# Routing and experts of a mixture layer in one stage, and the order of loads in an attention stage

## What was changed

In the mixture layer the two blocks become one. The norm's scratch tiles are released and taken again by the experts' tiles. In the last chunk's routing step TensorE issues the gate and up products of expert unit 0, and after the last mask has been copied those of unit 1, ahead of the shared expert's last down product. The mask has four buffers in place of two, ScalarE copies the last mask inside the last step, the second load of the spread mask is issued after the last mask's store (before: after that of chunk 4), and the seventeenth group of expert weights, which was loaded and split and never used, is left out. In the heads, the loads of `right` for head h + 2 come ahead of the store and the load for `scale` of head h, and VectorE computes the inverse sums of head h at the end of that head's tiles and no longer at the start of the next one's.

```diff
 # route_and_share, sync
-                    if c in (2, 4):
-                        for stored in mask_stored:
-                            sp.wait_ge(stored, 8 * c)
-                        spread_body(sp, c // 2 - 1)
+                    if c == 2:
+                        for stored in mask_stored[0:2]:
+                            sp.wait_ge(stored, 16)
+                        spread_body(sp, 0)
+                for stored in mask_stored[2:4]:
+                    sp.wait_ge(stored, 16)
+                spread_body(sp, 1)
                 for stored in mask_stored:
-                    sp.wait_ge(stored, 16 * CHUNKS // 2)
+                    sp.wait_ge(stored, 16 * CHUNKS // MASKS)
+                experts.sync(sp)
 # route_and_share, tensor
                     if not last:
                         turn_affinity(c + 1, 1 - j)
+                    if last:
+                        norm.wait_weights(pe, norm.early + PARTS)
+                        experts.unit_products(pe, 0, 0, 0, 0, 0)
...
                 each_chunk(step)
+                pe.wait_ge(mask_ready, CHUNKS)
+                experts.unit_products(pe, 0, 0, 0, 1, 1)
                 down_product(CHUNKS - 1, 1)
+                experts.tensor(pe, done=2)
 # route_and_share, scalar
                     act.activation(share[:, j, :], psum[:, GATE + j, :], ACT.Sigmoid).then_inc(share_ready, 1)
+                    if last:
+                        copy_mask(c, j)
...
-                copy_mask(CHUNKS - 1, 1)
+                for c in range(CHUNKS - 2, CHUNKS):
+                    norm.wait_low(act, c)
+                experts.scalar(act)
 # route_and_share, vector and gpsimd
-                leave(CHUNKS - 1, 1)
-                dve.wait_ge(added, CHUNKS)
+                experts.vector(dve, last_leave)
...
+                norm.wait_banks(pool)
+                experts.gpsimd(pool)
 # Experts, the walk of one unit
+    def unit_products(self, pe, group, pair, j, p, n):
...
+        after(pe, self.hidden_ready, n - 1)
+        for part, bank in ((0, self.GATE), (1, self.UP)):
+            last = product(pe, self.psum[:, bank + p % 2, :], ...)
+        last.then_inc(self.up_ready, 1)
+    # vector: after unit 1 comes first_units_done(), the last chunk's leave()
 # head_attention, sync
                 for h in range(COUNT):
+                    if h + 2 < COUNT:
+                        sp.wait_ge(scores_done, (h + 1) * TILES)
+                        load_head(sp, right, (0, 1), h + 2, right_loaded)
                     sp.wait_ge(inverse_ready, h + 1)
...
-                    if h + 2 < COUNT:
-                        sp.wait_ge(scores_done, (h + 1) * TILES)
-                        load_head(sp, right, (0, 1), h + 2, right_loaded)
 # head_attention, vector
-                    if s == 0 and h >= 1:
-                        invert(h - 1)
...
+                    if s == TILES - 2:
+                        invert(h)
                     if s == TILES - 2 and h >= 1:
                         u_lows(h - 1)
```

More of the change, by code:

```diff
@@ L143, in __init__ @@
     def __init__(self, sb, sem, tag, psum, consts, x, n_hi, n_lo, affine=None, keep=None,
-                 splits=(), late_splits=(), loads=(), copies=None, copied=None, x_dram=None):
+                 splits=(), late_splits=(), raws=None, loads=(), copies=None, copied=None, x_dram=None):
         self.early, splits = len(splits), [*splits, *late_splits]
@@ L164, in __init__ @@
         self.logs_taken = self.log_ready if keep is None else self.both_log_ready
-        self.raws = [sb(f"{tag}_raw{i}", [P, hi.shape[1]]) for i, (_, hi, _) in enumerate(splits)]
+        self.raws = raws or [sb(f"{tag}_raw{i}", [P, hi.shape[1]])[:, :] for i, (_, hi, _) in enumerate(splits)]
         self.raw_loaded = [sem(f"norm_raw_loaded{i}") for i in range(len(splits))]
@@ L196, in sync @@
         for raw, (source, _, _), arrived in zip(self.raws, self.splits, self.raw_loaded):
-            sp.dma_start(raw[:, :], source).then_inc(arrived, 16)
+            sp.dma_start(raw, source).then_inc(arrived, 16)
         for tile, source in self.loads:
@@ L296, in split @@
             pool.wait_ge(self.raw_loaded[i], 16)
-            pool.tensor_copy(hi, raw[:, :]).then_inc(self.split_high, 1)
+            pool.tensor_copy(hi, raw).then_inc(self.split_high, 1)
             pool.wait_ge(self.split_high, i + 1)
-            pool.tensor_tensor(lo, raw[:, :], f(hi), ALU.subtract).then_inc(self.split_low, 1)
+            pool.tensor_tensor(lo, raw, f(hi), ALU.subtract).then_inc(self.split_low, 1)
         for i in range(self.early):
@@ L333, in _, with route_and_share @@
                 norm.gpsimd(pool)
-def route_and_share(nc, tag, psum, consts, router, weights, n_hi, n_lo, mask_dram, x, spread_body, normalization):
+def route_and_share(nc, tag, psum, consts, router, weights, n_hi, n_lo, mask_dram, x, spread_body, mixture):
     identity = consts["identity"]
@@ L345, in route_and_share @@
         sb, sem = sb_in(ctx, nc), sems_in(ctx, nc, tag)
-        norm = normalization(sb, sem)
+        norm, experts = mixture(sb, sem)
         affinity = sb(f"{tag}_affinity", [P, 2, BANK])
@@ L352, in route_and_share @@
         routed = sb(f"{tag}_routed", [P, 2, 4, EXPERTS])
-        mask = sb(f"{tag}_mask", [EXPERTS, 2, BANK])
+        MASKS = 4
+        mask = sb(f"{tag}_mask", [EXPERTS, MASKS, BANK])
         share = sb(f"{tag}_share", [P, 2, BANK])
@@ L362, in route_and_share @@
         routed_ready, routed_turned, mask_ready = sem("routed"), sem("routed_turned"), sem("mask")
-        mask_stored = [sem("mask_stored_even"), sem("mask_stored_odd")]
+        mask_stored = [sem(f"mask_stored{i}") for i in range(MASKS)]
         up_ready, share_ready, silu_ready, hidden_ready = sem("up"), sem("share"), sem("silu"), sem("hidden")
@@ L418, in step @@
                         turn_affinity(c + 1, 1 - j)
-                    if not (isinstance(c, int) and c == 0):
+                    if last:
+                        norm.wait_weights(pe, norm.early + PARTS)
+                        experts.unit_products(pe, 0, 0, 0, 0, 0)
+                    if c > 0:
                         down_product(c - 1, 1 - j)
@@ L446, in copy_mask @@
                     act.wait_ge(routed_turned, c + 1)
-                    after(act, mask_stored[j], 16 * (c // 2))
-                    act.copy(mask[:, j, :], psum[0:EXPERTS, MASK, :]).then_inc(mask_ready, 1)
+                    after(act, mask_stored[c % MASKS], 16 * (c // MASKS))
+                    act.copy(mask[:, c % MASKS, :], psum[0:EXPERTS, MASK, :]).then_inc(mask_ready, 1)
                 def step(c, j, last):
@@ L511, in step, with last_leave @@
                                       ALU.mult).then_inc(hidden_ready, 1)
+                def last_leave():
+                    leave(CHUNKS - 1, 1)
+                    dve.wait_ge(added, CHUNKS)
                 norm.vector(dve)
                 each_chunk(step)
-                leave(CHUNKS - 1, 1)
-                dve.wait_ge(added, CHUNKS)
+                experts.vector(dve, last_leave)
             @block.gpsimd
@@ L525, in _ @@
                 each_chunk(step)
-def experts(nc, tag, psum, consts, dram, w_hi, w_lo, n_hi, n_lo, x, spread, spread_loaded, spread_body):
-    gate_dram, up_dram, down_dram = dram
+                norm.wait_banks(pool)
+                experts.gpsimd(pool)
+class Experts:
     PER = CHUNKS * GROUP
     GATE, UP, DOWN = 0, 2, 6
[L535 to L627, removed]
-                            act.wait_ge(up_ready, n + 1)
-                            act.activation(psum[:, GATE + p % 2, :], psum[:, GATE + p % 2, :], ACT.Silu).then_inc(silu_ready, 1)
-                            if not isinstance(n, int) or n > 0:
-                                high(n - 1, (p - 1) % GROUP)
-                walk(act, body)
-                high(GROUPS * PER - 1, GROUP - 1)
-            @block.vector
-            def _(dve):
-                def add(k, parity, pair, j):
-                    chunks = k * (2 * CHUNKS) + (parity * CHUNKS + pair * 2 + j)
-                    if isinstance(chunks, int) and chunks <= 0:
-                        return
-                    chunk = (pair * 2 + j - 1) % CHUNKS
-                    tokens = slice(chunk * BANK, (chunk + 1) * BANK)
-                    dve.wait_ge(down_done, chunks * GROUP)
-                    dve.tensor_tensor(x[:, tokens], x[:, tokens], psum[:, DOWN + (j + 1) % 2, :],
-                                      ALU.add).then_inc(added, 1)
-                def body(k, parity, pair):
-                    dve.wait_ge(spread_loaded[pair % 2], k * (32 * BODIES) + 32 * (parity * BODIES // 2 + pair // 2 + 1))
-                    for j in range(2):
-                        for p in range(GROUP):
-                            n = unit(k, parity, pair, j, p)
-                            dve.wait_ge(up_ready, n + 1)
-                            after(dve, hidden_ready, n - 1)
```

(164 more changed lines are left out.)

3 lines of the change are left out of this document (2 added, 1 removed).

## The computation

```python
x = x + 0.5 * ffn(layernorm(x)); x = x + attn(layernorm(x)); x = x + 0.5 * ffn(layernorm(x))   # then layer 1

def ffn(h):                                   # 64 experts of width 64, 8 chosen for each token
    affinity = sigmoid(h @ router_w)
    top_scores, top_idx = top_k(affinity, 8)
    top_w = top_scores / (sum(top_scores) + 1e-9)
    mask = sum over k of one_hot(top_idx) * top_w
    shared = (silu(h @ shared_gate_w) * (h @ shared_up_w)) @ shared_down_w
    act = silu(h @ expert_gate[e]) * (h @ expert_up[e])            # for every expert e
    return shared + sum over e of (act * mask[:, e]) @ expert_down[e]

def attn(h):                                  # y: the heads of h, 8 wide
    w = softmax(y @ y.T / sqrt(8));  return concat(w @ h for each head) @ weight
```

## Baseline

| what | value |
| --- | --- |
| time, median of 3 runs | 2703.54 us (2698.01 to 2705.41) |
| time of the profiled execution | 2697.12 us |
| its span | 2695.3 us |
| TensorE matmul busy | 2519.3 us, 93% |
| VectorE busy | 2166.5 us, 80% |
| ScalarE busy | 1826.3 us, 68% |
| GpSimd busy | 1213.5 us, 45% |
| mean DMA rate | 101 GB/s |

### One profiled run, no edit

The page is one execution under the profiler, slowest core; times in us unless marked ns, Lnnn a source line. Parts: engine busy times, 40 slices in busy tenths (PEclk is TensorE's granted clock), DMA queues, the critical chain, the costliest instruction groups (busy, mean ns, idle before and its releaser), DMA issues. The chain is left out here.

```text
span 2695.3 us, 34921 instructions
## 1 busy us (share of the span) xinstructions
PE 2519.3 (93%) x11075; PEld 1901.4 (71%) x11075; DVE 2166.5 (80%) x2872; ACT 1826.3 (68%) x3038; POOL 1213.5 (45%) x1258
## 2 busy tenths in 40 slices
PE   7899999996999999999999998899999999788888
PEld 4788888874666666666666665688888886567656
DVE  6677777776999999999989996777777776578665
ACT  4455555556888888888888985455555555657676
POOL 3566666664223323233223222366666664154401
PEclk9999999998999999999999998999999999888899
DMA  4566666645333333333333331566666660000001
GB/s 111 115 143 141 137 137 138 145 97 167 100 107 101 101 109 102 103 104 100 104 102 101 101 104 34 116 137 142 142 145 144 142 142 9 24 24 9 9 3 37
DMA packets 107384, 271.46 MB, mean 101 GB/s; under 512 B 30784, under 2 KB 35648, under 8 KB 107072
## 3 DMA queue, kind: packets, MB, share of 16 engines
q1 hardware_dynamic: 82192, 235.42, 35.1%
q0 software_dynamic: 24576, 33.62, 4.5%
q10 hardware_dynamic: 432, 0.20, 0.0%
HBM read 258.35 MB, written 10.76 MB: 100 GB/s over the span
## 5 line engine op out<-in xcount | busy, mean ns | idle before, releaser
L684 POOL TENSOR_TENSOR moe_experts_lo<-moe_experts_hidden,moe_experts_hi 128x512 fp32r<-128x512 f32 x512 | 661.0, 1291 | 341.6 <-ACT moe_experts_hi L622 341.5
L962 DVE TENSOR_TENSOR heads_e_lo<-heads_e,heads_e_hi 128x2048 fp32r<-128x2048 f32 x256 | 585.5, 2287 | 54.9 <-ACT heads_e_hi L910 52.3
L629 ACT ACTIVATE psum<-psum 128x512 f32<-128x512 f32 x512 | 298.0, 582 | 478.9 <-PE psum L90 478.9
L797 POOL DMA_DIRECT2D heads_left<-heads_parts x512 | 296.1, 600 | 678.5 <-PE psum L851 613.8
L903 ACT ACTIVATE heads_e<-psum 128x1024 f32<-128x1024 f32 x512 | 520.1, 1023 | 104.0 <-PE psum L851 104.0
L656 DVE TENSOR_TENSOR moe_experts_weighted<-moe_spread,psum 128x512 f32<-128x512 f32 x512 | 350.8, 685 | 189.8 <-PE psum L90 185.8
L88 PE MATMUL psum<-heads_e_hi,heads_v_lo 128*128 128x512 f32 x1024 | 425.3, 415 | 1.4 <-DVE heads_u L929 1.4
L88 PE MATMUL psum<-moe_n_hi,moe_w_lo 128*128 128x512 f32 x1024 | 400.8, 391 | 5.8 <-PEq L54 5.7
L89 PE MATMUL psum<-heads_e_lo,heads_v_hi 128*128 128x512 f32 x1024 | 402.5, 393 | 0.0
L90 PE MATMUL psum<-heads_e_hi,heads_v_hi 128*128 128x512 f32 x1024 | 401.2, 392 | 0.0
L89 PE MATMUL psum<-moe_n_lo,moe_w_hi 128*128 128x512 f32 x1024 | 399.8, 390 | 0.0
(11 more groups left out here) (403 smaller groups left out, 4057.2 us busy)
## 6 DMA issues: line engine op xcount, KB each, us to landing
moe_spread<-moe_mask SPq DMA_DIRECT2D x128, 1024.0 KB, 10.1
heads_right<-heads_parts SPq DMA_DIRECT2D x512, 64.0 KB
heads_left<-heads_parts POOLq DMA_DIRECT2D x512, 64.0 KB, 2.7
heads_scale<-heads_inverse_copy SPq DMA_DIRECT2D x64, 512.0 KB, 3.6
moe_experts_raw<-in_gate SPq DMA_DIRECT2D x16, 256.0 KB, 11.6
moe_experts_raw<-in_up SPq DMA_DIRECT2D x16, 256.0 KB, 11.6
moe_experts_raw<-in_down SPq DMA_DIRECT2D x16, 256.0 KB, 11.6
heads_parts<-heads_e_hi SPq DMA_DIRECT2D x16, 256.0 KB, 3.2
```

Source lines behind the costliest of these rows:

```text
L629: act.activation(psum[:, GATE + p % 2, :], psum[:, GATE + p % 2, :], ACT.Silu).then_inc(silu_ready, 1)
L684: pool.tensor_tensor(lo[:, p, :], hidden[:, p % 2, :], f(hi[:, p, :]), ALU.subtract).then_inc(low_ready, 1)
L797: eng.dma_start(f(tile[row:row + 2 * HEAD, h % 2, :]), parts_dram[dims, order:order + 2, at]).then_inc(loaded[h % 2], 16)
L962: dve.tensor_tensor(e_lo[:, s:s + 2, :], e[:, s % 4:s % 4 + 2, :], f(e_hi[:, s:s + 2, :]), ALU.subtract).then_inc(low, 1)
```

## Timing with the edit

Faster: a run takes 1.6% less time than it did.

| | before | after |
| --- | --- | --- |
| median time | 2704.26 us (2698.01 to 2705.41) | 2658.95 us (2655.64 to 2666.24) |
| profiled execution, its span | 2697.12 us, 2695.3 us | 2655.64 us, 2653.9 us |
| first to last scores of the heads | 645.6 to 1628.3: 982.7 us | 638.6 to 1595.1: 956.5 us |

The ratio is 0.9841, 95% interval 0.9815 to 0.9867: 43 us faster by the ratio, 45 us by the medians. Forecast were 2668.5 us and 2654 to 2685 us.

The account below looks back on a forecast made before the run. TensorE was taken to set the pace in the steady part of both touched stages, leaving only its idle at seams and head starts. Savings of 16 + 1 + 18 = 35 us turn 2703.5 into 2668.5 us, range 2654 to 2685.

Parts of the forecast that it names:

- The loop, forecast from an idle with no releaser: Start of heads: late loads of `right`, held behind the previous head's inverse, idle TensorE 24.6 us in 31 places.
- The heads' term, 18 us: Heads: earlier loads of `right` remove 31 idles of 0.55 to 0.6 us, leaving about 15.0 us a head.
- The seams, 16 us: Between routing and experts, both layers: unit 2 starts 8 us earlier than 82.48 us in each, 16 us in all.
- The unused seventeenth group, 1 us: Expert weights: leaving out the unused group frees engines that do not set the end, counted as 1 us.
- The rival, `scale` late for every head: Heads: `scale` 1 us late in 64 heads loses 64 us, kernel near 2750 us; chance of slower by over 0.3%: 0.03.

## Review

### Why the prediction was right, and where a size was off

**The main cause.** The forecast was 2668.5 us, 35 us less than before: 16 us at the two seams between routing and experts, 18 us in the heads, 1 us for unused weights. Measured were 2658.95 us. The kernel became faster (ratio 0.9841, 0.9815 to 0.9867) mostly because a loop through SyncE's queue no longer sets the pace of the heads. In the kernel before, the loads of `right` for head h + 2 stood behind the inverse sums of head h, their store and the load of `scale`; those sums were computed after the first scores of head h + 1, and the loads were issued only some 9 us before head h + 2 was to begin (9.1 us at the head that starts at 736.59 us). The stage took 982.7 us from first to last scores, and 956.5 us after the change: 26.2 of the 41.4 us that the trace's span lost. In the kernel before with four more stores in that loop (1.35 us of the queue) TensorE idled 0.88 us more in each head, the stage took 1066.1 us and the kernel was 3.0% slower; that shows that time in this queue becomes time of the heads.

**The loop, forecast from an idle with no releaser: held.** The prediction took the 24.6 us of TensorE's idle in 31 places for late loads of `right`, though the trace named nobody. With either of the two edits alone (loads first, or inverse sums early) the stage took 955.6 or 956.6 us; with neither it took 987.4 us, beside the same new seams. Each edit takes the wait away by itself, so both together give no more than one. The prediction had the loads start a third of a head earlier; they start two thirds earlier, 19.3 us ahead of their scores in place of 9.1. That much was not needed: with the inverse sums early and the loads still behind the store it was 10.8 us, and the gain was the same.

**The heads' term, 18 us: mis-sized.** Measured 26.2 us in the two traces, and 26.7 us with the heads' change alone. The term of the forecast that was mis-sized is "31 times 0.55 to 0.6 us": it priced all 31 idles by one that it had looked at and by one pair of periods (15.00 and 15.61 us) from early in the stage. The whole-span row said 24.6 / 31 = 0.79 us. The issues of `scale` from the first to the last head give the average period over all heads, 15.45 us before and 15.00 us after, so 0.45 x 63 = 28 us. The end point of the prediction, 15.0 us a head, was met; the start was sampled too low.

**The seams, 16 us: held.** The seam is the stretch from the last chunk's shared gate matmul to unit 2, the third unit of the experts. Unit 2 of the experts was to start 8 us earlier in each layer; the seam shrank by 7.8 and 7.9 us. The chain was as forecast: table load at 72.12 us (forecast 71.9), hidden tile at 74.09 + 0.69, unit 2 at 74.84 (forecast 74.5). In the changed kernel with nothing but the two early units put back behind the routing, the seam was 15.5 us long: of the 7.8 us, 5.7 come from the early units, and the 2.1 that stay come from the missing end of the stage and the rest of the merge, which no run takes apart. The early units fill TensorE's waits, so the granted clock of the seam is 1.00 (0.78 with the units late, 0.71 before), and they let ScalarE load its table 5.7 us earlier in the seam (7.03 us into it in place of 12.75). The clock behind the seam is not as sure: in the kernel with the seam's change alone it fell to 0.75 right behind unit 2, 3.1 us of the gain were lost there, and the whole gain was 12 us, 9 to 16.

The level behind those numbers is visible in the spacing of matmuls of 512 columns: 0.43 us between starts in the kernel before from 78.09 us on, and 0.23 us after the clock rose. The Trainium skill, "TensorE: Matmul & The Clock Gate", Part 1, gives 426.7 ns at 1.2 GHz and 215.7 ns at 2.4 GHz for back-to-back matmuls of this size; the trace agrees with the first and is a little above the second.

The table load took 1.28 us in each of these traces, and the silu behind it started 0.01 us after its end (72.12 + 1.28 = 73.40, silu at 73.41), with the cast ahead of it over at 72.10. The Trainium skill, "ScalarE: Activation LUTs", "What ACT_TABLE_LOAD costs", counts the same 1283 ns and about 1380 ns of drain besides; the first agrees with the trace, the second does not show here, and the measurement decides.

**The unused seventeenth group, 1 us: nothing seen.** The change also left out a group of expert weights that was loaded and split and never used. No run has that edit alone. From unit 2 to the first load of the next stage the layers took 524.30 and 524.16 us with it, 524.71 and 524.37 us without. In the kernel with the seam's change alone, also without it, they took 526.27 and 525.91 us at a lower clock. If the group was worth 1 us, these stretches do not show it.

**The rival, `scale` late for every head: did not happen.** The strongest way to a slower kernel was that the loads of `right`, now first in the queue, would make `scale` 1 us late in each of 64 heads. VectorE's wait for that load is 6.2 us in 10 places in the heads before, and 8.4 us in 13 after. In the changed kernel the queue has issued the loads of `right` at 728.43 us, and the inverse sums of that head are ready at 729.22.

**What no term held.** The end of the heads, from the last scores to the next layer's first load, took 22.0 us before and 20.0 after. The prediction had nothing for it, and it belongs to the change. In the kernel before VectorE waits there for the last head's `scale`:

```profile
DVE heads_u L929 <- DMA heads_scale<-heads_inverse_copy: 5.9, 1, 5.9
```

This wait is gone in all four kernels that compute the inverse sums early, and the end takes 19.9 to 20.0 us in them (granted clock 0.99 or 1.00); in the four that compute them late, it is there and the end takes 21.6 to 23.5 us (0.89 to 0.92).

The other two differences stay open. The second mixture layer's norm and routing took 57.2 us before and 54.2 after, at 0.92 and 0.97, and between 53.9 and 57.6 us in the six other kernels; with the heads' change alone they took 57.1 us and with the seam's alone 57.6. The layers behind the second mixture layer are the same code and took 446.0 us before, 450.5 us after and between 444.4 and 454.7 us in the six other kernels, in no order of what was changed. The first of them took 66.6 us at a granted clock of 0.97 and then 69.4 us at 0.93. I count neither of these two for or against the change. It is partly luck that they and the end of the heads nearly cancel, so that 41.4 us of span come close to 7.8 + 7.9 + 26.2 = 41.9 us.

### What to carry to other kernels

A queue that issues both a feedback (a result stored, waited for and read back) and the prefetch of a later step makes the prefetch wait for the feedback; if the loop takes as long as a step, it sets the pace of some steps although the trace names no releaser. Here that was about half of the heads, beside a TensorE that was busy for 949.1 of 982.7 us. Lengthening the suspected loop by a known time tests it: here 1.35 us in the queue came back as 0.88 us of idle a step, and another 0.44 us a step came from a lower granted clock. Split such a difference into idle and busy time before you compare it with what you put in. Price a repeated wait by its total over all its places or by the average period of the whole stage, never by the one instance that was looked at. At the seam of two stages, work that is ready anyway belongs into the waits of the last step, where it also keeps the clock up and pulls forward the table load behind it.

### What the runs showed of the hardware that was not expected

The four executions of the changed kernel took 2655.64, 2657.09, 2660.80 and 2666.24 us at a mean granted clock of 0.978, 0.976, 0.974 and 0.971: the same kernel, 10.6 us or 0.4% apart, and the slower the lower the clock. In the eight traces the layers that no edit touched took 444.4 to 454.7 us. So a difference of 0.4% in the time of one launch can be just that. The clock fell behind the seam of one kernel (0.75 in the 6.92 us from unit 2 on) and stayed at 1.00 in another with the same instructions. At the last down product of routing it differed with what TensorE had done just before: in the kernel before and in the one with late units the last down product of routing came after 3.65 and 3.74 us of idle and began at the lower level (0.80 and 0.77 us for its first matmul), while in the changed kernel, after 1.33 us of idle, the same matmul took 0.50 us. A longer idle alone did not decide it: with the stores issued twice, some heads that began after 1.70 to 3.55 us of idle ran at 0.90 or lower and others at 1.00.
